# Relative-position terms transposed in fp32 before their split, and rows of ones read from DRAM, in a four-layer vision kernel

## The edit

`rel[u]` is transposed as it is, in fp32: 112 columns at once (28 positions of 4 heads, every third head), 9 transposes an image into one `big` tile. ScalarE makes the first bf16 part from PSUM, VectorE the other two (at the end of stage `pad`), each on 112x768, and three DMAs put the parts in `qr[u]`; the first `top` step of the image waits for them. The rows of ones come from DRAM with three more loads at the start, and the memsets are gone.

```diff
-        kinds = {"ln": "s", "qk": "b", "v": "b", "rel": "bb", "rel_rows": "bbb", "top": "b", "top_rows": "s",
+        kinds = {"ln": "s", "qk": "b", "v": "b", "rel": "bb", "rel_rows": "b", "top": "b", "top_rows": "s",
...
-        INIT_LOADS = B + REL_RING
+        INIT_LOADS = B + REL_RING + ATT_RING
...
+            for r in range(ATT_RING):
+                sp.dma_start(ks_ring[r][QK_ROWS:S_ROWS, :, :].rearrange("p h n -> p (h n)"), rows[3:3 + PARTS, :])\
+                  .then_inc(init_loaded, 16)
...
+                if stage == "rel_rows":                                    # sync engine
+                    nth = NTH[stage, k, u]
+                    if u >= REL_RING:
+                        sp.wait_ge(*filled(USES["attn", 0, u - REL_RING, LAST_LOGITS[0]][0]))
+                    for p in range(PARTS):
+                        sp.wait_ge(rel_step, nth * 3 + p + 1)
+                        sp.dma_start(qr[u][p * 2 * WS:(p + 1) * 2 * WS, :], qr_part[p][0:2 * WS * GH, :]).then_inc(qr_loaded[u], 16)
...
                 if stage == "rel_rows":                                    # tensor engine
-                    pe.wait_ge(rel_step, (NTH["shift", 0, u] + 1) * 4)
+                    pe.wait_ge(rel_loaded[u], 16 * (2 * len(REL_PIECES) + 1))
...
-                        for j in range(GH):
-                            for t, lo, hi in ((0, 0, WH), (1, WH, WN), (2, WN, N)):
-                                terms = rel_part[0:hi - lo, t, :, :].rearrange("p a (r h) -> p a r h", h=NH)
-                                last = nc.tensor.transpose(out[:, j * N + lo:j * N + hi], terms[:, :, :, g * GH + j],
-                                                           identb[0:hi - lo, 0:hi - lo])
-                        last.then_inc(full[uses[g][0]], 1)
+                        for t, lo, hi in ((0, 0, WH), (1, WH, WN), (2, WN, N)):
+                            last = nc.tensor.transpose(tile(uses[0])[0:2 * WS * GH, g * N + lo:g * N + hi],
+                                                       rel[u][0:hi - lo, t, g::NG], ident[0:hi - lo, 0:hi - lo])
+                    last.then_inc(full[uses[0][0]], 1)
...
-                    sources = USES["rel_rows", 0, u, 0][NG - 1:] if (k, n) == (0, 0) else []
-                    for count in inputs(uses[0], *sources):
+                    if (k, n) == (0, 0):
+                        pe.wait_ge(const_loaded, 16)
+                        pe.wait_ge(qr_loaded[u], 16 * PARTS)
+                    for count in inputs(uses[0]):
...
                 if stage == "rel_rows":                                    # scalar engine
-                        nc.scalar.copy(qr[u][0:REL_ROWS, g * GH * N:(g + 1) * GH * N],
-                                       big16[0:REL_ROWS, uses[g][0], 0:GH * N]).then_inc(taken[uses[g][0]], 1)
+                    nc.scalar.copy(qr_part[0][0:2 * WS * GH, :], tile(uses[0])[0:2 * WS * GH, 0:NG * N]).then_inc(rel_step, 1)
...
-                    for r in range(ATT_RING):                              # vector engine
-                        last = vec.memset(ks_ring[r][QK_ROWS:S_ROWS, :, :], 1.0)
-                    last.then_inc(setup_ones, 1)
...
-                    vec.tensor_copy(rel_part[0:WH, :, 0, :], rel[u][0:WH, :, :]).then_inc(rel_step, 1)
-                    vec.tensor_tensor(rel_rest[u][0:WH, :, :], rel[u][0:WH, :, :], rel_part[0:WH, :, 0, :], ALU.subtract).then_inc(rel_step, 1)
-                    vec.tensor_copy(rel_part[0:WH, :, 1, :], rel_rest[u][0:WH, :, :]).then_inc(rel_step, 1)
-                    vec.tensor_tensor(rel_part[0:WH, :, 2, :], rel_rest[u][0:WH, :, :], rel_part[0:WH, :, 1, :], ALU.subtract)\
-                       .then_inc(rel_step, 1)
...
+                    nth, use, span = NTH[stage, k, u], USES["rel_rows", 0, u, 0][0], slice(0, 2 * WS * GH)
+                    dve.wait_ge(rel_step, nth * 3 + 1)
+                    vec.tensor_tensor(rel_rest[u][span, :], tile(use)[span, 0:NG * N], qr_part[0][span, :], ALU.subtract)\
+                       .then_inc(taken[use[0]], 1)
+                    vec.tensor_copy(qr_part[1][span, :], rel_rest[u][span, :]).then_inc(rel_step, 1)
+                    vec.tensor_tensor(qr_part[2][span, :], rel_rest[u][span, :], qr_part[1][span, :], ALU.subtract)\
+                       .then_inc(rel_step, 1)
```

More of the change, by code:

```diff
@@ L222, in program @@
         qk_part = [sb(f"qk_part{p}", [P, QKM, N], BF16) for p in range(PARTS)]
-        rel_part = sb("rel_part", [P, 3, PARTS, 2 * WS * NH], BF16)
+        qr_part = [sb(f"qr_part{p}", [P, NG * N], BF16) for p in range(PARTS)]
         qs_ring = [sb(f"qs{r}", [P, NH * N], BF16) for r in range(ATT_RING)]
@@ L270, in program @@
         g_raw = part(P, at, NT, NPOS * NH)
-        rel_rest = part(P, at, 3, 2 * WS * NH)
+        rel_rest = part(P, at, NG * N)
         p_small = part(PAD_ROW + 1, at, NH, SMALL)
@@ L317, in program @@
         setup_zero = sem("setup_zero")
-        setup_ones = sem("setup_ones")
         setup_rows = [sem(f"setup_rows{u}") for u in range(B)]
@@ L332, in program @@
         rel_step = sem("rel_step")
+        qr_loaded = [sem(f"qr_loaded{u}") for u in range(B)]
         pad_step = [sem(f"pad_step{u}") for u in range(B)]
@@ L452, in _ @@
             for r in range(REL_RING):
-                sp.dma_start(qr[r][REL_ROWS:R_ROWS, :], rows).then_inc(init_loaded, 16)
+                sp.dma_start(qr[r][REL_ROWS:R_ROWS, :], rows[0:3, :]).then_inc(init_loaded, 16)
+            for r in range(ATT_RING):
+                sp.dma_start(ks_ring[r][QK_ROWS:S_ROWS, :, :].rearrange("p h n -> p (h n)"), rows[3:3 + PARTS, :])\
+                  .then_inc(init_loaded, 16)
             for n in L0_SEGMENTS:
@@ L616, in _ @@
                 if stage == "rel_rows":
-                    pe.wait_ge(const_loaded, 16)
-                    pe.wait_ge(rel_step, (NTH["shift", 0, u] + 1) * 4)
+                    pe.wait_ge(rel_loaded[u], 16 * (2 * len(REL_PIECES) + 1))
+                    for count in inputs(uses[0]):
+                        pe.wait_ge(*count)
                     for g in range(NG):
-                        for count in inputs(uses[g]):
-                            pe.wait_ge(*count)
-                        out = big16[0:REL_ROWS, uses[g][0], :]
-                        for j in range(GH):
-                            for t, lo, hi in ((0, 0, WH), (1, WH, WN), (2, WN, N)):
-                                terms = rel_part[0:hi - lo, t, :, :].rearrange("p a (r h) -> p a r h", h=NH)
-                                last = nc.tensor.transpose(out[:, j * N + lo:j * N + hi], terms[:, :, :, g * GH + j],
-                                                           identb[0:hi - lo, 0:hi - lo])
-                        last.then_inc(full[uses[g][0]], 1)
+                        for t, lo, hi in ((0, 0, WH), (1, WH, WN), (2, WN, N)):
+                            last = nc.tensor.transpose(tile(uses[0])[0:2 * WS * GH, g * N + lo:g * N + hi],
+                                                       rel[u][0:hi - lo, t, g::NG], ident[0:hi - lo, 0:hi - lo])
+                    last.then_inc(full[uses[0][0]], 1)
                 if stage == "top":
@@ L660, in _ @@
                         pe.wait_ge(*read(USES["v", k, u, 0][0]))
-                        pe.wait_ge(setup_ones, 1)
                     if kind == "P":
@@ L821, in _ @@
                 if stage == "rel_rows":
[L822 to L825, removed]
-                        nc.scalar.copy(qr[u][0:REL_ROWS, g * GH * N:(g + 1) * GH * N],
-                                       big16[0:REL_ROWS, uses[g][0], 0:GH * N]).then_inc(taken[uses[g][0]], 1)
+                    nth = NTH[stage, k, u]
+                    if nth:
+                        _, _, u2, _ = [step for step in ORDER if step[0] == stage][nth - 1]
+                        act.wait_ge(qr_loaded[u2], 16 * PARTS)
+                    act.wait_ge(*filled(uses[0]))
+                    nc.scalar.copy(qr_part[0][0:2 * WS * GH, :], tile(uses[0])[0:2 * WS * GH, 0:NG * N]).then_inc(rel_step, 1)
                 if stage == "pad":
@@ L978, in _ @@
                     last.then_inc(taken[uses[0][0]], 1)
-                if stage == "shift":
-                    nth = NTH[stage, k, u]
+                if stage == "pad":
                     dve.wait_ge(setup_zero, 1)
                     dve.wait_ge(rel_loaded[u], 16 * (2 * len(REL_PIECES) + 1))
-                    if nth:
-                        _, _, u2, _ = [step for step in ORDER if step[0] == stage][nth - 1]
-                        dve.wait_ge(*filled(USES["rel_rows", k, u2, 0][NG - 1]))
-                    vec.tensor_copy(rel_part[0:WH, :, 0, :], rel[u][0:WH, :, :]).then_inc(rel_step, 1)
-                    dve.wait_ge(rel_step, nth * 4 + 1)
-                    vec.tensor_tensor(rel_rest[u][0:WH, :, :], rel[u][0:WH, :, :], rel_part[0:WH, :, 0, :], ALU.subtract).then_inc(rel_step, 1)
-                    dve.wait_ge(rel_step, nth * 4 + 2)
```

(15 more changed lines are left out.)

## What the kernel has to compute

```python
attn = jnp.einsum('bqd,bkd->bqk', q * scale, k)
Rh = rel_pos_h[_REL_IDX]
Rw = rel_pos_w[_REL_IDX]
rq = q.reshape(-1, WS, WS, HD)
rel_h = jnp.einsum('bhwc,hkc->bhwk', rq, Rh)
rel_w = jnp.einsum('bhwc,wkc->bhwk', rq, Rw)
attn = attn + rel_h[..., None] + rel_w[:, :, :, None, :]
attn = jax.nn.softmax(attn.reshape(-1, WS * WS, WS * WS), axis=-1)
out = attn @ v
```

## The kernel as it stood

| what | value |
|---|---|
| time, median of 3 runs | 395.14 us (387.69 to 396.93) |
| the profiled execution: time / span | 389.54 us / 387.7 us |
| PE busy | 341.5 us, 88% |
| DVE / ACT busy | 221.3 us, 57% / 149.3 us, 38% |
| PE's share of the chain that ended last | 76% |
| of it the transposes of L626 | 9% |
| on that chain, DVE / issue / DMA | 8% / 6% / 5% |
| mean granted TensorE clock | 0.881 |

### Profiler output for the unedited kernel

The page is one execution under the profiler, slowest core; times in us unless marked ns, Lnnn a source line. Parts: engine busy times, 40 slices in busy tenths (PEclk is TensorE's granted clock), DMA queues, the critical chain, the costliest instruction groups (busy, mean ns, idle before and its releaser), DMA issues.

```text
span 387.7 us, 6643 instructions
## 1 busy us (share of the span) xinstructions
PE 341.5 (88%) x2568; PEld 278.7 (72%) x2568; DVE 221.3 (57%) x494; ACT 149.3 (38%) x263; POOL 39.5 (10%) x87
## 2 busy tenths in 40 slices
PE   1658699899799989998999897959879999999996
PEld 1436488779677968897887766754557577898986
DVE  4873955936761686257566488855873851430125
ACT  3323432134113335425566533407445737414230
POOL 1035100000000020011030105000102000010000
PEclk9959968855565897799999999986999999999999
DMA  8543879704660000000007204880045000000001
GB/s 257 189 139 87 234 230 348 237 1 112 170 157 0 2 4 2 0 2 3 3 2 189 57 2 122 237 229 2 4 118 129 2 2 3 3 0 22 0 2 63
DMA packets 24319, 32.57 MB, mean 84 GB/s; under 512 B 2870, under 2 KB 19930, under 8 KB 23904
## 3 DMA queue, kind: packets, MB, share of 16 engines
q1 hardware_dynamic: 22528, 29.28, 26.5%
q10 hardware_dynamic: 1760, 2.86, 2.0%
HBM read 19.05 MB, written 12.93 MB: 82 GB/s over the span
## 4 chain that ended last, share of the span: by engine, by line
PE 76%; DVE 8%; issue 6%; DMA 5%; ACT 2%; ACTq 1%; SPq 1%; DVEq 0%
PE big L712 11%; PE big L626 9%; PE big L722 7%; PE one L561 5%; PE big L590 5%; PE big L603 5%; DVE top L1030 3%; PE one L579 3%; PE big L701 3%; PE big L527 3%; PE big L529 3%; PE big L546 3%; PE big L530 2%; PE big L547 2%; DMA qs<-area 2%
## 5 line engine op out<-in xcount | busy, mean ns | idle before, releaser
L1030 DVE TENSOR_REDUCE top<-big 98x4 f32<-98x784 f32 (+1 forms) x48 | 51.3, 1094 | 41.6 <-PE big L547 28.8
L852 ACT ACTIVATE probs<-big 98x784 f32<-98x784 f32 (+1 forms) x48 | 42.9, 922 | 42.5 <-PE big L530 31.4
L712 PE MATMUL big<-area,par 128*128 128x256 f32 x192 | 43.8, 386 | 0.6 <-DVE top L1030 0.6
L712 PEld LDWEIGHTS big<-area,par 128*128 128x128 f32 x192 | 36.6, 194 | 7.2 <-issue 2.4
L626 PE MATMUL big<-con,rel_part 98*84 98x98 bf16 x144 | 34.9, 350 | 3.5 <-issue 2.0
L626 PEld LDWEIGHTS big<-con,rel_part 98*84 98x84 bf16 x144 | 28.2, 227 | 10.7 <-issue 4.4
L1100 DVE TENSOR_TENSOR x<-big,x 128x384 f32<-128x384 f32 x20 | 11.1, 554 | 43.0 <-PE big L722 33.5
L1143 POOL TENSOR_TENSOR var<-mv,eps 128x2 f32<-128x2 f32 x20 | 4.0, 202 | 288.0 <-DVE mv L930 288.0
L722 PE MATMUL big<-par,area 128*128 128x192 f32 x192 | 32.8, 327 | 0.1
L579 PE MATMUL one<-par,area 128*96 128x128 f32 x80 | 14.1, 305 | 21.3 <-DVE area L935 11.3
L722 PEld LDWEIGHTS big<-par,area 128*128 128x128 f32 x192 | 31.2, 190 | 0.7 <-issue 0.3
(11 more groups left out here) (130 smaller groups left out, 593.2 us busy)
## 6 DMA issues: line engine op xcount, KB each, us to landing
qs<-q_parts SPq DMA_DIRECT2D x8, 576.0 KB, 5.0
ks<-k_main SPq DMA_DIRECT2D x8, 384.0 KB, 5.8
rel_scratch<-area ACTq DMA_DIRECT2D x4, 660.0 KB, 5.7
q_parts<-qk_part SPq DMA_DIRECT2D x8, 288.0 KB, 2.8
k_main<-qk_part SPq DMA_DIRECT2D x8, 192.0 KB, 3.0
q_parts<-qk_part SPq DMA_DIRECT2D x8, 192.0 KB, 2.9
ks<-k_rest SPq DMA_DIRECT2D x8, 192.0 KB, 5.9
par<-packed SPq DMA_DIRECT2D x1, 1440.0 KB, 5.8
```

The costliest lines, as they stand in the source:

```text
L712: last = mm(tile(use)[:, m % 4 * N:(m % 4 + 1) * N], w_fc1_all[k][:, kt, m * P:(m + 1) * P], xt_all[u][:, kt, :], start=kt == 0, stop=kt == 1)
L852: nc.scalar.activation(probs[nth % 2][0:rows, kt, :, 0:cols], tile(uses[0])[0:rows, :].rearrange("p (j n) -> p j n", j=GH)[:, :, 0:cols], ...
L1030: vec.tensor_reduce(top[u][0:rows, t, g * GH:(g + 1) * GH], out[0:rows, :].rearrange("p (j n) -> p j n", j=GH)[:, :, 0:cols], AX.X, ALU.ma ...
```

## Timing with the edit

Run time went down by 4.9%.

The kernel after the change takes 369.58 us (median of 4 runs, 367.6 to 371.8) against 392.44 us before (median of 4, 387.69 to 396.93), a ratio of 0.9509 with a 95% interval of 0.939 to 0.9628. The profiled executions are 371.8 us after and 389.54 us before, so between the two traces only 17.7 us of span are to be explained; the profile of before is one of its shorter executions and that of after is its longest.

What follows compares the result with a forecast made beforehand. The prediction took TensorE to bound the kernel where the change acts. It summed 15 us (transposes), 5 (start), 1 (lighter split) and 2 (clock) to 23 us, so about 372 us from 395.14, range 359 to 386 us.

Steps and rivals of the forecast that it cites:

- the two sources of the gain: Fewer transposes on TensorE, about 15 us over four images, and the memsets gone at the start, 5 us.
- The start: Last of three memsets holds the layer norms while TensorE idles 4.63 us; with the memsets gone, 5 us gained.
- the lighter split: Four splits of some 1.21 us an operation give way to cheaper ones; waits on VectorE shorten about 1 us in all.
- Images a to c: Gain per image: most of the new path hidden at a (5 us), gain lost at b (0), about half lost at c (3).
- The transposes: On TensorE, 8.79 us of bf16 transposes an image become about 1.9 us in fp32, 6.9 us less an image.
- the way to the first reader: Copy, three VectorE operations and a DMA before the first row maxima, 6.5 us, where a single copy stood.
- The copy: ScalarE's copy on the new path before the first row maxima, about 1 us.
- the split: Three VectorE operations on the new path before the first row maxima, about 2.5 us.
- The transfer: The DMA on the new path before the first row maxima, about 3 us with its issue.
- Image d: Other TensorE work in the order hides the 6.5 us path, so the transposes' 6.9 us is gained.
- The clock: Shorter transpose bursts keep TensorE's granted clock up longer, though new idle time may pull it down; 2 us gained.
- The other side: Blocked sync queue and busy DMA engines land transfers some 8 us later, clock low: 400 us; slower by over 2%, 0.03.

## Afterwards

### Why the prediction was right

The prediction was 372 us, 23 us below before. Measured were 369.58 us, 22.9 us below before by the medians and 19.1 us by the ratio of 0.9509. The direction and the two sources of the gain were right, and the size lies in the range. That it came so close is in part luck, since the single terms miss by up to 7 us and cancel. Point by point:

**The main cause is two things.** First, 36 bf16 transposes an image became 9 in fp32; with this alone (and its copy, split and transfers) the kernel took 375.68 us, a ratio to before of 0.9582, which is 16.4 us. Of this, 8.5 us came at image d, where the transposes went from 8.71 to 1.82 us. Second, three memsets of VectorE on 3 partitions and 3072 columns, 2.62 us each and about 9.7 us with the gaps between them, stood on the chain of waits at the start. With the rows of ones loaded from DRAM and nothing else changed, the kernel took 384.48 us, a ratio of 0.9793, which is 8.1 us (4.0 to 12.2 us). On top of the fp32 transposes the same step was worth only 2.9 us by the ratios and 3.3 us by the traces, give or take some 6 us, so how much of the start reaches the end of the full change stays open.

**The start.** The prediction took TensorE's 4.63 us idle stretch for the whole price of the memsets and counted 5 us, and 1 us for the lighter split. The transposes of image a came 11.2 us earlier. The idle stretch was only the first effect: the next layer norm of before waited 1.27 us more, and from 20 to 31 us the granted clock was 0.53, where the kernel without the memsets had 1.00 from 18 to 31 us. So here the delay of the engine that feeds TensorE cost the wait and then time at the low clock. The 9.03 to 9.7 us of the memsets on the chain were the better bound for the lead at image a.

**Images a to c.** This is the step that missed by most. The prediction counted 5, 0 and 3 us of gain for a, b and c. The traces show −2.1, −1.6 and +0.6 us. The transposes did shrink as forecast (to 1.80 or 1.90 us from about 8.7 us an image), but the way to the first reader was forecast at 6.5 us and took, from the end of the transposes to the first row maxima, 10.8 us at a, 9.4 us at b and 7.7 us at c. The copy (0.80 us) and the split (2.5 us) were sized right. VectorE still had 2.5 us of `pad` ahead of the split at b and 1.0 us at c, which was left out. The transfer took 3.3 to 3.4 us from the end of the split at b and c, about as forecast. At a it landed some 6.5 us after its last issue, behind 1.2 MB of queries and keys for the same image, with the DMA share at 0.88. And the work of TensorE that was to hide the way was short: 2.8 us at image a, about 2 us at c. With the transfers and their waits left out (and with them the position bias), the stretch from a to b took 8.8 us less, that from b to c 4.4 us and that from c to d 1.9 us, but the whole trace only 9.8 us: 2.7 us went to the memsets that this kernel needed at its start, and 2.8 us behind d, at a clock of 0.85 against 1.00.

With the split ahead of `pad`'s arithmetic the time didn't change (373.99 us, a ratio to before of 0.9543). At b the split then ended 2.4 us earlier, counted from the transposes, and the row maxima began 0.1 us earlier, with the DMA share at 1.00 behind the split. The Trainium skill, page "DMA: Bandwidth & Descriptors", section "Issuing engines are not separate DMA queues", says that DMAs of all issuing engines run on the same 16 DMA engines and interleave; by that, issuing these small transfers from another engine would still leave them to share the DMA engines with the backlog. No run here shows what it would change, as another queue wasn't tried.

**Image d.** The prediction counted 6.9 us with the transfer hidden behind other TensorE work. Measured were 8.5 us: 6.9 us of transposes and 1.6 us that go with the clock (0.92 before and 1.00 after over the same 136 matmuls).

**The clock.** The prediction counted 2 us, on the reading that shorter bursts keep it up. By the mean granted clock (0.881 of 387.7 us before, 0.908 of 370.0 us after), taking the missing share at half speed, TensorE spent 92 us at 1.2 GHz before and 68 us after. Before, the clock fell within each of the four bursts of bf16 transposes, from 1.00 at their start to 0.50 (0.60 to 0.67 over the bursts). After, it didn't fall at d (1.00 to 160 us), but it did in the waits at a to c (0.55 at b). The Trainium skill, page "TensorE: Matmul & The Clock Gate", section "Part 4: PE-mode transpose", says that transpose-mode matmuls don't count as busy time for the clock in the usual way; the four falls within bursts in which TensorE was busy all the time agree with it. The bursts themselves took 8.7 to 8.8 us each. How much of the gain is clock as a whole isn't settled: stretches behind the fall share other causes.

**VectorE.** The lighter split was counted at 1 us. With the fp32 transposes alone, and the memsets kept, the transposes of a started 1.7 us earlier.

**The other side.** The strongest way to a slower kernel was that transfers land some 8 us late at all four images and the clock stays low in the idle stretches. The transfers were on the path at a, b and c, with waits of 8.04, 8.23 and 5.77 us, and the clock did stay low there; but only at a did the transfer itself land late. All of it was paid from the smaller transposes; at d the order of the work hid the transfer.

By stretches of the trace the forecast terms were 6 (start and split), 5, 0, 3, 6.9 and 2 us, 22.9 us in all. Measured were 11.2, −2.1, −1.6, +0.6, 8.5 and 1.2 us, which makes 17.7 us of span.

### What to carry to other kernels

VectorE's memsets in this kernel cost by their columns and not by their partitions (2.62 us for 3 x 3072, 0.48 us for 32 x 512), so constant rows of few partitions and many columns are better set by a load that nothing waits for, as here. Fewer, wider transposes paid where other TensorE work lay between them and their reader (8.5 us at image d). Where the reader followed at once, the path through a copy, a split and a DMA (8 to 11 us here) took back all that the transposes gave. Moving the split ahead of other VectorE work gave nothing there; placing other TensorE work ahead of the reader wasn't tried. When a wait is weighed, ask what it does to the clock behind it, and what stands second behind it: removing three waits of 22.0 us together took 9.8 us off the trace, with 2.7 us for its own added memsets still in it.

### What the hardware showed that wasn't expected

- The granted clock fell while TensorE was busy without a pause. In all four bursts of 36 bf16 transposes it was 1.00 at the start and 0.50 some 2 to 3 us later; here image b's, in windows of the kernel before:

```profile
73.20:75.00 1.80, 1.80 (x9) 1.55 (x9) 1.70 (x5) 0.00 (x0) 0.00 (x0) 0.96 0.46 148
75.00:77.00 2.00, 2.00 (x10) 1.64 (x9) 1.86 (x10) 0.93 (x1) 0.00 (x0) 0.50 0.17 46
```

  It then stayed at 0.50 up to 108 us, though TensorE was busy for 9.1 us of the 10 us from 82 us, 8.1 us of the next 10 us and all of the 6 us behind them.
- The low clock cost the transposes themselves little. By their start times in the trace, three bf16 transposes in a row took 0.68 us at a granted clock of 1.00 and 0.74 us at 0.50; the 136 matmuls of image d's stretch, of mixed kinds, took 1.5 us more at 0.92 than at 1.00.
- At the same granted clock of 1.00 a bf16 transpose of 84 columns took 0.23 us and an fp32 one of 112 columns 0.20 us (three in a row 0.68 and 0.61 us). Both read their weights with a step, every twelfth and every third element; the weight loads took 221 and 178 ns (medians). Why the narrower bf16 one was slower wasn't tested.
